# A fifth tile for gathered rows, and a second expert group's weights loaded over attention buffers

## The chip, the cores and the metric

One core of a Trainium2 chip runs the whole kernel in one launch. The metric is the device time of one execution in microseconds (us), as the median of the runs shown. Engines are named as the profile names them: PE (TensorE matmuls) and PEld (its weight loads), DVE (VectorE), ACT (ScalarE), POOL (GpSimd), SP (SyncE, which here only issues DMAs).

## What is computed

The reference is a small transformer layer for 16 samples (B = 16), cut here to what the text needs:

```python
h = concat([patches(x) @ W.T + b,                 # 16 image rows per sample
            layernorm(word[ids0] + pair[ids3, ids4] + npi[ids1] + posi[ids2]
                      + time2vec(age) + time2vec(delay))], axis=1)   # 512 text rows, 192 wide
h = h + nystrom_attention(layernorm(h))           # 12 heads, 64 landmarks
h = h + soft_moe(layernorm(h))                    # 64 experts, each 192 -> 768 -> 192
```

For every text row four table rows are fetched by index: word, npi, posi and one of 64 rows of a table of all (modality, segment) pairs.

## The kernel before, in words

The program is a series of blocks, each with a barrier at its end: `setup`, `landmarks`, `pseudo_inverse`, `attention`, `experts`, `combine`. Within a block each engine runs its own list of instructions, written out by hand, and waits on semaphores.

**Gathered rows.** The 512 text rows of a sample lie on 128 partitions in four tiles (TT = 4). The buffer `c.got` holds one sample: four tiles, four tables, 192 numbers. `gather_rows` (L254 to L260) issues 16 indirect DMAs on POOL's queue, one for each tile and table, each counted on `c.gathered`. The indices of the sample are first copied to `c.idx_b`, since an indirect DMA reads its indices from there. `setup` gathers sample 0.

`landmarks` (from L563) has one turn per sample. In a turn POOL runs `sum_rows(b)` (L626 to L637: three additions over 128x768 numbers and a small one, into `emb`) and then `gathers(b + 1)` (L618 to L624): the copy of the indices, a wait for it, a spare addition, and the 16 gathers. DVE runs two samples ahead: in its turn b it comes to `pair_rows(b + 2)` (L964 to L967), which waits for all 16 gathers of that sample and adds two tables to the two others in place. POOL's next `sum_rows` waits for `pair_rows`. Later in the turn DVE's `moments(0, b + 2)` (L969 on) waits for that sum. So pair_rows, sum, gathers and the landing of the gathers form a ring, once around per turn:

```python
            with gp.Fori(0, B - 1) as b:
                sum_rows(b)
                gathers(b + 1)
            sum_rows(B - 1)
```

On DVE the next instruction after `pair_rows` is `peak(2)`, a maximum over scores in PSUM (L1012); ACT's exponentials (L890) wait for it, and PE's scores and transposes (L701, L718) wait for ACT. DVE's first turns stand before the loop (from L1091): there `pair_rows(1)` comes right after `embed(0)`.

**Expert weights.** 64 experts are taken in 16 groups of four. A group has two loads of 2304 KB, `w1` (to 128 x 2 x 2304 numbers) and `w2` (to 128 x 4 x 6 x 192). `load_experts(i, u)` (L1902 to L1911) issues both on SP's queue, for group 2i + u into buffer u; a w1 buffer comes free when layer 1 of its group is done (`first`), a w2 buffer when layer 2 is done (`second`). Group 0 is loaded early in `attention` (its buffers 0 exist already). The buffers 1 are made after `attention`, in the room that its tiles leave; so group 1 is loaded at the start of `experts`. There SP loads w1 and then w2 of a group and stores the result of the group two before it (`store`, L1941 to L1944), in a loop over pairs of groups. PE runs `layer1` (L1979 to L1993), then `layer2` (L1995 to L2012: transposes through `hT`, then the matmuls with w2) of each group, in this order. After the last load SP issues the loads of `c.CT` (router rows for `combine`) and reads the stored results back (`results`, into V).

**Attention.** SP's list in `attention` is `load(b)` (a sample's `qb`), and `store(b)` (its `CT`, after PE's `eCT` of sample b and ACT's and DVE's copies). The tiles e1, kl, p1T, qb and zb take 5 x 768, 12 x 64, 6 x 528, 2 x 528 and 6 x 32 numbers per partition. Sample 15 is the last whose probabilities are computed (`probs4`, then `out_img`), in turn 14 of the block's turns 0 to 16.

## Time and profile before

| what | us |
|---|---|
| median of the 3 runs (1527.49 to 1534.92) | 1529.59 |
| the profiled execution, its own time | 1528.45 |
| span of its instructions, first to last | 1526.4 |
| PE, DVE, ACT, POOL busy in the span | 1229.5, 1018.1, 733.5, 466.0 |
| `landmarks`, from the first `pair_rows` of its loop to the last | 138 to 565 |
| `experts` | 1314 to 1500 |

The profiled execution is 1.14 us under the median; 2.05 us of it lie outside the span. In the rows a line such as L967 is a line of the kernel; "[2.61 <-DMA got...]" is the idle time of the engine before the instruction, and what ended it. "issue" is idle time that ends without a releaser that the profile shows. The chain that ended last holds only the last 26 us (the combine stage), so the stages before it are read from their own waits.

### The profile page before, as it was taken

To read this page: it belongs to the slowest core of one execution; us is meant where nothing else is said; L and a number is where in the kernel's file an instruction comes from. 1 tells how busy PE (TensorE), PEld (TensorE's weight loads), DVE (VectorE), ACT (ScalarE), POOL (GpSimd) and SP (SyncE) were. 2 spreads that over 40 slices of the span, in tenths; PEclk is the share of its full clock that TensorE was granted. 3 is DMA by queue.
4 is the path that set the end of the run, shared out by engine and by line. 5 is a ranking of instruction groups with operands and counts; after the bars stand their busy time and mean duration, and the time that the engine had idled before them with its cause. 6 is when DMAs were issued, how large, how long until landed. Compare 5 with 4: busy or idle time off the path is not lost. (4 is left out here: it accounts for less than half of the span.)

```text
span 1526.4 us, 36953 instructions
## 1 busy us (share of the span) xinstructions
PE 1229.5 (81%) x13672; PEld 884.9 (58%) x13672; DVE 1018.1 (67%) x2744; ACT 733.5 (48%) x1566; POOL 466.0 (31%) x528
## 2 busy tenths in 40 slices
PE   5119889879898889799998889898899886666775
PEld 3106667656676667599998445555556554333334
DVE  4847888879897876476655578878888886111115
ACT  2125667657676665354444455555555554201100
POOL 2367776667776660022200110111111100000000
PEclk9657999999999999899998899999999999798888
DMA  5012223222222220100000400000100000599997
GB/s 107 22 42 72 71 69 91 62 61 68 72 70 74 79 61 20 41 4 24 24 24 18 158 19 18 32 21 18 32 21 25 27 19 7 206 422 424 422 422 261
DMA packets 53189, 142.22 MB, mean 93 GB/s; under 512 B 8225, under 2 KB 30150, under 8 KB 48966
## 3 DMA queue, kind: packets, MB, share of 16 engines
q1 hardware_dynamic: 34902, 112.22, 19.5%
q0 software_dynamic: 12288, 25.18, 6.6%
q10 hardware_dynamic: 5920, 3.64, 0.8%
q8 instruction: 65, 1.06, 0.3%
q14 instruction: 14, 0.11, 0.0%
HBM read 118.94 MB, written 22.07 MB: 92 GB/s over the span
## 5 line engine op out<-in xcount | busy, mean ns | idle before, releaser
L701 PE MATMUL psum<-lm_k,lm_ql 128*128 128x64 f32 (+1 forms) x384 | 124.8, 457 | 30.1 <-ACT lm_p L890 30.1
L680 PE MATMUL psum<-lm_hnT,late_room 96*128 96x288 f32 (+1 forms) x384 | 105.4, 419 | 18.4 <-ACT lm_hnT L807 18.4
L701 PEld LDWEIGHTS psum<-lm_k,lm_ql 128*128 128x128 f32 x384 | 70.1, 205 | 84.4 <-issue 84.4
L890 ACT ACTIVATE lm_p<-psum,lm_small 128x576 f32<-128x576 f32 x96 | 70.9, 739 | 74.3 <-DVE lm_small L1012 72.8
L1446 PE MATMUL psum<-const,at_e 128*128 128x128 f32 x480 | 71.2, 286 | 36.5 <-ACT at_p1T L1624 32.4
L1629 ACT ACTIVATE at_e<-at_e 128x768 f32<-128x768 f32 (+1 forms) x80 | 67.0, 837 | 67.4 <-DVE at_e L1743 67.4
L680 PEld LDWEIGHTS psum<-lm_hnT,late_room 96*128 96x128 f32 x384 | 71.4, 196 | 34.7 <-issue 20.4
L2036 DVE COPY ex_hT<-psum 128x768 f32<-128x768 f32 x16 | 15.3, 958 | 110.4 <-PE psum L2003 110.4
L1742 DVE TENSOR_REDUCE at_neg<-psum 128x12 f32<-128x768 f32 (+1 forms) x80 | 75.8, 947 | 19.0 <-PE psum L1437 12.9
L1208 PE MATMUL psum<-pi_r,pi_q 64*64 64x80 f32 (+1 forms) x2304 | 83.9, 226 | 4.4 <-DVE pi_r L1260 4.3
L1227 ACT ACTIVATE pi_q<-psum 128x480 f32<-128x480 f32 x96 | 54.8, 571 | 65.8 <-PE psum L1201 65.8
L1012 DVE TENSOR_REDUCE lm_small<-psum 128x1 f32<-128x576 f32 x96 | 72.4, 755 | 21.0 <-PE psum L701 20.0
L1446 PEld LDWEIGHTS psum<-const,at_e 128*128 128x128 f32 x480 | 54.9, 144 | 54.2 <-ACT at_p1T L1624 44.6
L2026 ACT ACTIVATE ex_hs<-psum 128x768 f32<-128x768 f32 x16 | 13.0, 811 | 151.1 <-PE psum L1992 151.1
L1208 PEld LDWEIGHTS psum<-pi_r,pi_q 64*64 64x64 f32 x2304 | 80.1, 133 | 6.2 <-DVE pi_r L1260 6.2
L1624 ACT ACTIVATE at_p1T<-psum 128x256 f32<-128x256 f32 (+3 forms) x160 | 60.0, 426 | 48.9 <-PE psum L1446 48.9
L258 POOL DMA_INDIRECT got<-in_L_txt_npi_table,idx_b x64 | 71.6, 1119 | 23.3 <-issue 23.3
L1743 DVE TENSOR_TENSOR at_e<-psum,at_neg 128x768 f32<-128x768 f32 (+1 forms) x80 | 76.4, 955 | 2.8
L1401 POOL COPY h<-at_hw 128x768 f32 (+1 forms) x16 | 13.2, 823 | 200.2 <-DVE at_hw L1772 200.2
L258 POOL DMA_INDIRECT got<-modal_seg_table,idx_b x64 | 67.7, 1058 | 19.5 <-issue 19.5
L258 POOL DMA_INDIRECT got<-in_L_txt_word_table,idx_b x64 | 66.2, 1034 | 21.1 <-issue 18.6
L258 POOL DMA_INDIRECT got<-in_L_txt_posi_table,idx_b x64 | 63.2, 987 | 22.7 <-issue 22.7
(298 smaller groups left out, 3206.3 us busy)
## 6 DMA issues: line engine op xcount, KB each, us to landing
ex_w<-in_L_ffn_w SPq DMA_DIRECT2D x32, 2304.0 KB, 18.2
q_rows<-lm_q SPq DMA_DIRECT2D x16, 528.0 KB, 3.3
at_qb<-q_rows SPq DMA_DIRECT2D x16, 528.0 KB, 3.4
attn_rows<-lm_x SPq DMA_DIRECT2D x16, 192.0 KB, 3.4
pi_x_in<-attn_rows SPq DMA_DIRECT2D x16, 192.0 KB, 2.6
out<-h SPq DMA_DIRECT2D x16, 192.0 KB, 2.5
out<-h ACTq DMA_DIRECT2D x16, 192.0 KB, 2.5
router_rows<-at_CT SPq DMA_DIRECT2D x16, 132.0 KB, 2.3
```

The lines of the kernel that those rows point to most:

```text
L258: gp.indirect_dma_start(out=c.got[:, k, r, :], out_offset=None, in_=t[table] if table else c.pair_dram, in_offset=bass.IndirectOffsetOnAxi ...
L680: last = nc.tensor.matmul(ps[:, bank(product), 0:width], c.wT[:, e, lo:lo + P], hnT[:, e, c0:c0 + width], start=(e == 0), stop=(e == 1))
L701: last = nc.tensor.matmul(ps[:, bank(f"sim3_{p}") + c0 // 512, 0:n], ql[:, 2 * p:2 * p + 2, :], src[:, c0:c0 + n], start=True, stop=True)
L890: nc.scalar.activation(p3[:, p % 3, :], src, ACT.Exp, bias=small[:, 3, p:p + 1], accum_out=small[:, 4, p:p + 1]).then_inc(exp3, 1)
L1012: nc.vector.tensor_reduce(small[:, 3, p:p + 1], src, AX.X, ALU.max, negate=True).then_inc(max3, 1)
L1208: last = nc.tensor.matmul(bb[s][at, p, lo:EV], q[at, s, p, 0:M], r[at, s, p, lo:EV], start=True, stop=True)
L1227: nc.scalar.activation(q[:, s], a[s], ACT.Copy).then_inc(q_in[s], 1)
L1446: last = nc.tensor.transpose(out[:, P * p:P * p + P], e1[:, k, HW * p:HW * p + HW], c.ident)
L1624: return nc.scalar.activation(dst, src, ACT.Copy, scale=scale)
L1629: nc.scalar.activation(e1[0:n, k, :], e1[0:n, k, :], ACT.Exp).then_inc(exp_in, 1)
L1742: ch.link(nc.vector.tensor_reduce(neg[0:n, k % 2, :], src, AX.X, ALU.max, negate=True))
L1743: nc.vector.tensor_tensor(e1[0:n, k, :].rearrange("p (h m) -> p h m", m=M), src, neg[0:n, k % 2, :].unsqueeze(2).to_broadcast([n, NH, M]), ...
```

## The change

Gathered rows. `got` gets a fifth tile. An even sample lies in tiles 0 to 3, an odd one in tiles 1 to 4. While sample b is in four of them, the fifth is free, and one tile of sample b + 1 is gathered into it "ahead": tile 0 of an even sample, its last tile of an odd one. On POOL's queue a turn is now `sum_rows(b)`, 12 gathers of sample b + 1 (`gather_others`), then 4 gathers of sample b + 2 (`gather_ahead`) into the tile that sample b has left. The indices of two samples are held. `landed` is counted on two semaphores, and `pair_rows` waits for both. POOL's loop takes two samples in one pass.

Expert weights. There are three w1 buffers and two w2 buffers. Buffers 1 of both exist before `attention`, which puts its tiles e1 and kl into w1's and p1T, qb and zb into w2's. At the end of `attention` SP loads group 1 into them: w1 when `probs4` of sample 15 is done, w2 when `out_img` of it is. In `experts` SP's loop is written out; w1 runs one group further ahead than w2.

```diff
-                c.idx_b = sb("idx_b", [P, 4, TT], U32, where=two)
-                c.got = sb("got", [P, TT, 4, H], where=two)
+                c.idx_b = sb("idx_b", [P, 2, 4, TT], U32, where=two)
+                c.got = sb("got", [P, TT + 1, 4, H], where=two)
...
+AHEAD = [(0,), (TT - 1,)]
+OTHERS = [tuple(range(1, TT)), tuple(range(TT - 1))]
+AHEAD_IN, OTHERS_IN = 16 * 4, 16 * 4 * (TT - 1)
-def gather_rows(gp, c, t):
-    for k in range(TT):
+def gather_rows(gp, c, t, odd, tiles, landed):
+    for k in tiles:
...
-            gather_rows(gp, c, t)
+            gather_rows(gp, c, t, 0, AHEAD[0], c.ahead_in)
+            gather_rows(gp, c, t, 0, OTHERS[0], c.others_in)
+            gp.wait_ge(c.ahead_in, AHEAD_IN)
+            gather_rows(gp, c, t, 1, AHEAD[1], c.ahead_in)
...
+            def gather_others(b, odd):
                 nc.gpsimd.tensor_tensor(spare_p[:], c.const[:, 0:1], c.const[:, 0:1], ALU.add)
-                gather_rows(gp, c, t)
+                gather_rows(gp, c, t, odd, OTHERS[odd], c.others_in)
+            def gather_ahead(b, odd):
+                gp.wait_ge(c.ahead_in, b * AHEAD_IN)
+                nc.gpsimd.tensor_copy(c.idx_b[:, odd], c.idx[:, :, bass.ds(b * TT, TT)]).then_inc(gp_done, 1)
+                gp.wait_ge(gp_done, b - 1)
+                nc.gpsimd.tensor_tensor(spare_p[:], c.const[:, 0:1], c.const[:, 0:1], ALU.add)
+                gather_rows(gp, c, t, odd, AHEAD[odd], c.ahead_in)
...
-            with gp.Fori(0, B - 1) as b:
-                sum_rows(b)
-                gathers(b + 1)
-            sum_rows(B - 1)
+            with gp.Fori(0, B // 2 - 1) as pair:
+                for odd in range(2):
+                    b = 2 * pair + odd
+                    sum_rows(b, odd)
+                    gather_others(b + 1, 1 - odd)
+                    gather_ahead(b + 2, odd)
+            sum_rows(B - 2, 0)
+            gather_others(B - 1, 1)
+            sum_rows(B - 1, 1)
...
-                ve_.wait_ge(c.gathered, b * (16 * 4 * TT) + 16 * 4 * TT)
-                nc.vector.tensor_tensor(c.got[:, :, 0:2, :], c.got[:, :, 0:2, :], c.got[:, :, 2:4, :], ALU.add).then_inc(paired, 1)
+                ve_.wait_ge(c.ahead_in, b * AHEAD_IN + AHEAD_IN)
+                ve_.wait_ge(c.others_in, b * OTHERS_IN + OTHERS_IN)
+                rows = c.got[:, bass.ds(b % 2, TT)]
+                nc.vector.tensor_tensor(rows[:, :, 0:2, :], rows[:, :, 0:2, :], rows[:, :, 2:4, :], ALU.add).then_inc(paired, 1)
...
+    lent1 = c.w1[1][:].rearrange("p a f -> p (a f)")
+    lent2 = c.w2[1][:].rearrange("p n f d -> p (n f d)")
...
-            load_experts(sp, c, t, 0, 0)
+            load_first(sp, c, t, 0)
+            load_second(sp, c, t, 0)
             load(2)
             with sp.Fori(0, B - 3) as b:
                 load(b + 3)
                 store(b)
+            F_.wait_full(sp, "probs4", B - 1)
+            load_first(sp, c, t, 1)
             store(B - 3)
+            F_.wait_full(sp, "out_img", B - 1)
+            load_second(sp, c, t, 1)
             store(B - 2)
             store(B - 1)
...
-            load_experts(sp, c, t, 0, 1)
-            with sp.Fori(0, turns - 1) as i:
-                for u in range(2):
-                    load_experts(sp, c, t, i + 1, u)
-                    store(i, u)
+            load_first(sp, c, t, 2)
+            for g in range(2, GROUPS):
+                i, u = (g - 2) // 2, g % 2
+                if g + 1 < GROUPS:
+                    sp.wait_ge(first[u], ONE + i + 1)
+                    load_first(sp, c, t, g + 1)
+                sp.wait_ge(second[u], ONE + i + 1)
+                load_second(sp, c, t, g)
+                store(i, u)
```

`load_first(g)` issues w1 of group g into w1 buffer g % 3, `load_second(g)` w2 into w2 buffer g % 2, with the same source addresses and sizes as before. `layer1` waits for and reads w1 buffer g % 3.

## Rows read from the trace of the kernel before

**Rows 1.** Stretches: us, busy us of PE, PEld, DVE, ACT, POOL, PEclk, DMA share, GB/s
```profile
138.00:565.00 427.00, 380.30 (x2919) 284.18 (x2917) 358.69 (x924) 284.60 (x650) 298.29 (x286) 0.97 0.25 71
...
1340.00:1360.00 20.00, 12.59 (x204) 6.86 (x212) 2.63 (x4) 2.62 (x3) 0.73 (x4) 0.91 1.02 423
```

**Rows 2.** Waits of DVE from 138 to 566: us in total, times, longest
```profile
DVE got L967 <- DMA got<-modal_seg_table,idx_b: 24.5, 8, 5.7
```

**Rows 3.** Timeline of DVE: pair_rows (L967) and the instruction before one of them (L1007)
```profile
99.16 1.76 DVE L967 TENSOR_TENSOR got<-got 128x1536 f32<-128x1536 f32 x1 [14.30 <-DMA got<-modal_seg_table,idx_b]
...
137.96 1.76 DVE L967 TENSOR_TENSOR got<-got 128x1536 f32<-128x1536 f32 x1
...
432.23 1.76 DVE L967 TENSOR_TENSOR got<-got 128x1536 f32<-128x1536 f32 x1
...
462.27 0.16 DVE L1007 SCALAR_TENSOR_TENSOR lm_nshift<-lm_mv,lm_rstd 128x4 f32<-128x4 f32 x1
465.04 1.76 DVE L967 TENSOR_TENSOR got<-got 128x1536 f32<-128x1536 f32 x1 [2.61 <-DMA got<-modal_seg_table,idx_b]
...
496.79 1.76 DVE L967 TENSOR_TENSOR got<-got 128x1536 f32<-128x1536 f32 x1
...
564.63 1.76 DVE L967 TENSOR_TENSOR got<-got 128x1536 f32<-128x1536 f32 x1 [3.43 <-DMA got<-modal_seg_table,idx_b]
```

**Rows 4.** Stretches of 10 us after a pair_rows without and with a wait
```profile
432.20:442.00 9.80, 9.46 (x97) 6.89 (x99) 9.49 (x15) 6.19 (x16) 7.03 (x7) 1.00 0.11 42
...
465.00:475.00 10.00, 6.97 (x50) 4.79 (x49) 8.21 (x12) 5.00 (x11) 7.00 (x7) 0.83 0.00 0
```

**Rows 5.** Timeline of POOL in one turn: first and last addition, five of its 16 gathers
```profile
434.07 1.81 POOL L628 TENSOR_TENSOR lm_emb<-got 128x768 f32<-128x768 f32 x1 [3.88 <-DVE got L967]
...
439.86 0.20 POOL L636 TENSOR_TENSOR lm_emb<-lm_emb,late_room 128x4 f32<-128x4 f32 x1 [0.19 <-POOL lm_emb L634]
...
440.96 0.99 POOL L258 DMA_INDIRECT got<-in_L_txt_word_table,idx_b  x1 [0.26 <-issue]
...
452.79 2.51 POOL L258 DMA_INDIRECT got<-in_L_txt_npi_table,idx_b  x1 [0.30 <-issue]
...
456.85 0.94 POOL L258 DMA_INDIRECT got<-modal_seg_table,idx_b  x1 [0.30 <-issue]
...
461.85 0.94 POOL L258 DMA_INDIRECT got<-modal_seg_table,idx_b  x1 [0.30 <-issue]
```

**Rows 6.** Timeline of DVE in the same turn: moments of the sum, and fractions (L960)
```profile
442.05 1.13 DVE L972 BATCH_NORM_STATS2 lm_stats<-lm_emb 128x6 f32<-128x192 f32 x4
...
452.73 1.75 DVE L960 SCALAR_TENSOR_TENSOR lm_turns<-lm_whole,lm_turns 128x1536 f32<-128x1536 f32 x1
```

**Rows 7.** Timeline of POOL: a long idle time between two gathers (one of two such)
```profile
313.56 1.05 POOL L258 DMA_INDIRECT got<-in_L_txt_npi_table,idx_b  x1 [4.09 <-issue]
```

**Rows 8.** Instructions that touch ex_w: ns shortest/median/longest, first and last start
```profile
L1908 SPq MOVE ex_w<-in_L_ffn_w x14: 29/29/29, 1321.1 to 1467.0; - x14
```

**Rows 9.** Timeline at the end of attention: last probs of sample 15; CT copy of sample 14
```profile
1268.63 0.87 PE L1446 MATMUL psum<-const,at_e 128*128 128x128 f32 x6 [0.35 <-ACT at_p1T L1624]
...
1290.19 0.59 ACT L1624 ACTIVATE at_CT<-psum 64x512 f32<-64x512 f32 x1 [2.11 <-PE psum L1551]
```

**Rows 10.** Timeline at the end of experts: layers of groups 14 and 15, result, read-back
```profile
1479.93 3.76 PE L2011 MATMUL psum<-ex_w,ex_hT 128*32 128x192 f32 x48 [1.05 <-DVE ex_hT L2036]
...
1484.84 2.64 PE L1992 MATMUL psum<-ex_w,ex_xg 64*32 64x384 f32 x48 [1.15 <-DMA ex_w<-in_L_ffn_w]
...
1491.28 2.16 PE L2011 MATMUL psum<-ex_w,ex_hT 128*32 128x192 f32 x48 [1.05 <-DVE ex_hT L2036]
...
1493.50 0.36 DVE L2039 COPY ex_ys<-psum 128x192 f32<-128x192 f32 x1 [2.28 <-PE psum L2011]
...
1499.46 0.31 SPq L1935 DMA_DIRECT2D V<-expert_rows  x1
```

**Rows 11.** DMA issues of the page: count, KB each, median us to landing
```profile
router_rows<-at_CT SPq DMA_DIRECT2D x16, 132.0 KB, 2.3
```

More of the change, by code:

```diff
@@ L232, in build @@
                 pseudo_inverse(nc, c, lambda n, s, d=F32: sb("pi_" + n, s, d, work), sem)
-        names = ("w1_in", "w2_in", "first", "second")
-        c.w1_in, c.w2_in, c.first, c.second = ([sem(f"ex_{n}_{u}") for u in range(2)] for n in names)
+        names = ("w2_in", "first", "second")
+        c.w2_in, c.first, c.second = ([sem(f"ex_{n}_{u}") for u in range(2)] for n in names)
+        c.w1_in = [sem(f"ex_w1_in_{u}") for u in range(3)]
         c.b1, c.b1_in = sb("ex_b1", [P, F]), sem("ex_b1_in")
@@ L241, in build @@
         c.ct_in, c.b2_in, c.y_in = sem("co_ct_in"), sem("co_b2_in"), sem("co_y_in")
-        c.w1 = [sb("ex_w1_0", [P, G // 2, 3 * F])]
-        c.w2 = [sb("ex_w2_0", [P, G, FC, H])]
+        c.w1 = [sb(f"ex_w1_{u}", [P, G // 2, 3 * F]) for u in range(2)]
+        c.w2 = [sb(f"ex_w2_{u}", [P, G, FC, H]) for u in range(2)]
         with ExitStack() as work:
             attention(nc, c, t, lambda n, s, d=F32: sb("at_" + n, s, d, work), sem)
-        c.w1.append(sb("ex_w1_1", [P, G // 2, 3 * F]))
-        c.w2.append(sb("ex_w2_1", [P, G, FC, H]))
+        c.w1.append(sb("ex_w1_2", [P, G // 2, 3 * F]))
         with ExitStack() as work:
@@ L1404, in _ @@
             keys(0)
[L1405 removed]
+            ch.link(nc.gpsimd.memset(zb, 0.0))
             values(0)
@@ L1899, with load_first, load_second @@
 GROUPS = NE // G
-def load_experts(sp, c, t, i, u):
-    e0 = i * (2 * G) + G * u
-    if not isinstance(i, int):
-        sp.wait_ge(c.first[u], ONE + i)
-    pairs = t["L0_ffn_w1"][bass.ds(e0, G)].rearrange("(a q) r h -> a (q r) h", q=2)
-    sp.dma_start(c.w1[u][:], pairs.rearrange("a (p k) h -> p a (k h)", k=3)).then_inc(c.w1_in[u], 16)
-    if not isinstance(i, int):
-        sp.wait_ge(c.second[u], ONE + i)
-    sp.dma_start(c.w2[u][:], t["L0_ffn_w2"][bass.ds(e0, G)].rearrange("n (p c) d -> p n c d", c=FC)).then_inc(c.w2_in[u], 16)
+def load_first(sp, c, t, g):
+    pairs = t["L0_ffn_w1"][G * g:G * g + G].rearrange("(a q) r h -> a (q r) h", q=2)
+    sp.dma_start(c.w1[g % 3][:], pairs.rearrange("a (p k) h -> p a (k h)", k=3)).then_inc(c.w1_in[g % 3], 16)
+def load_second(sp, c, t, g):
+    sp.dma_start(c.w2[g % 2][:], t["L0_ffn_w2"][G * g:G * g + G].rearrange("n (p c) d -> p n c d", c=FC)).then_inc(c.w2_in[g % 2], 16)
 def experts(nc, c, t, sb, sem):
@@ L1924, in experts @@
     names = ("xg_in", "gelu", "turned", "turned_in", "ys_in", "ys_out")
-    w1_in, w2_in, first, second = c.w1_in, c.w2_in, c.first, c.second
+    first, second, w2_in = c.first, c.second, c.w2_in
     xg_in, gelu, turned, turned_in, ys_in, ys_out = ([sem(f"ex_{n}_{u}") for u in range(2)] for n in names)
@@ L1979, in layer1 @@
             def layer1(i, u):
-                te.wait_ge(w1_in[u], i * 16 + 16)
+                g3 = 2 * i + u
+                te.wait_ge(c.w1_in[g3 % 3], 16 * (g3 // 3 + 1))
                 te.wait_ge(xg_in[u], 2 * i + 2)
@@ L1988, in layer1 @@
                                 x = xg[rows, u, k, a, :] if k < 3 else pick[rows, u, a, :]
-                                w = w1[u][rows, a, F * k:F * k + F] if k < 3 else c.b1[rows, :]
+                                w = w1[g3 % 3][rows, a, F * k:F * k + F] if k < 3 else c.b1[rows, :]
                                 w = w.rearrange("p (n s c) -> p s n c", s=2, c=3)[:, part]
```

39 lines of the change are left out of this document (19 added, 20 removed).

## The prediction

> **What bounds the kernel now.** I read the page first (no engine is full over the whole span), then stretches by stage. In `landmarks` PE is busy for 380.3 and DVE for 358.7 of 427 us; in `experts` the DMA engines are full at 423 GB/s while PE has 12.6 of 20 us [rows 1]. The change touches these two stages, with a different limit in each.
>
> In `landmarks` I then read what ended DVE's waits. The largest is `pair_rows` for the last gather: 24.5 us in 8 waits [rows 2]. DVE's timeline shows what they cost. From 432.23, a turn that starts with no such wait, DVE is done with the instruction ahead of the next `pair_rows` at 462.27 + 0.16 = 462.43, so a turn of its own work is 30.2 us. There it stands until 465.04, the wait of 2.61. The turn after that waits for no gather but takes 31.75 us, up to 496.79 [rows 3]. The reason is PE's clock: after a `pair_rows` without wait the granted clock is 1.00 (2.4 GHz); after one with a wait, in which PE too runs dry, it is 0.83 on average over ten us, a mixture with 1.2 GHz [rows 4]. This is 1.55 us behind a wait, on top of the wait.
>
> The wait itself is the ring pair_rows, sum, gathers, landing. POOL's additions start at 434.07, the first gather at 440.96, the last ends at 462.79 [rows 5]; its data are there 2.25 us later (465.04). So 16 gathers stand one after another on the path, 5.00 us for four (456.85 to 461.85).
>
> **The change part by part, `landmarks`.**
>
> *Four gathers leave the path.* Without the copy of the indices ahead of them (0.27 us less), the twelfth gather ends at 456.85 + 0.94 - 0.27 = 457.5 [rows 5], lands at 459.8, and DVE comes at 462.43 [rows 3]: 2.7 us to spare. From 137.96 to 564.63 are 13 turns, 426.7 us; at 30.2 they take 392.6. **Gain 34.1 us** (24.5 of waits, 9.6 of slow turns behind them). The wait of 3.43 before the last `pair_rows` has its slow turn behind 564.63: **1.55** more.
>
> *The start of the stage.* `pair_rows(1)` waits 14.30 us [rows 3] and what follows it in DVE's and ACT's lists comes after it. Twelve instead of sixteen gathers bring it 5.0 us earlier. POOL's four gathers ahead then end near 97.5 (99.16 less the landing of 2.25, and 0.6 of added work), 1.6 us after `pair_rows(1)`; the sum starts 1.84 behind `pair_rows` in any turn (432.23 to 434.07). **Gain 5.0.** In `setup` four gathers more are issued on POOL, 5 us; POOL has nothing else in its list until `pair_rows(0)`: nothing.
>
> *What is late next.* POOL's turn today is 434.07 to 462.79, 28.7 us. It gets a second spare addition and a wait, 0.6 us: 29.3, free at 463.4, where the next sum can start at 464.3. The last gather ahead then starts at 462.45, at the very place of `pair_rows`. What such a meeting costs shows in the gather of 452.79: it took 2.51 instead of 0.94 because it met the DVE instruction of 452.73, which like `pair_rows` has two SBUF inputs of 1536 columns [rows 5, 6]. But a gather held by `pair_rows` ends some 0.8 us after it (452.79 + 2.51 against 452.73 + 1.75), so the sum is 0.7 late and doesn't get later from turn to turn. DVE needs the sum at 442.05, and it is there at 440.06 [rows 5, 6]: 2.0 us cover it. If this cover were gone, each us goes to DVE's turn. I take nothing, and keep 0 to 1.5 us a turn.
>
> The Trainium skill (SBUF — State Buffer, "SBUF: two separate sides") speaks against the change here: DVE with two SBUF inputs and a GpSimd operation share a port pair that whoever comes first locks, and the other blocks fully. By it DVE's `pair_rows` could also be held by a gather, up to 0.94 us in each of 13 turns, and the sum would be 12 us smaller (1495). The DVE instruction of 452.73 took 1.75 with gathers around it and `pair_rows` 1.76 with POOL idle [rows 3, 6], so on DVE's side the trace shows no hold; I stay with zero.
>
> *DVE's list.* `pair_rows` gets a second wait and a buffer offset from b % 2: some ten register instructions. No row shows DVE's; on SP one is 29 ns [rows 8]. Lower bound 0, hidden behind the 0.16 us instructions ahead; upper bound 0.4 us a turn; a gain is excluded, since DVE only gets more to do. I take 0.2: **minus 2.6.**
>
> *POOL's stray stalls.* Twice a gather starts some 4 us late with nothing that releases it (4.09 in the row) [rows 7]. Such a stall exceeds the 2.7 us to spare by 1.4. Bounds 0 to 5.6 each (all of it and a slow turn); I take 1.5 for each of two: **minus 3.0.**
>
> **`experts`.**
>
> *Two loads fewer.* At 423 GB/s [rows 1] the 4.72 MB of group 1 take 11.15 us, and the queue stays full, because w1 of a group is now asked for two layers earlier than it is needed. So the last w2, which I place at 1490.4 (5.6 us after w1 of group 15, on which PE waits until 1484.84), lands at 1479.3.
>
> *The end of the chain.* The order is new: w2 of group 14 is now the last load but one, and lands 5.6 us earlier, at 1473.7. PE must run layer 2 of group 14 (2.16 us at full clock, 3.76 at half, which I take, since it has waited) and then all of layer 1 to layer 2 of group 15 (1484.84 to 1491.28: 6.44) [rows 10]. Layer 2 of group 15 starts at 1483.9 instead of 1491.28: 7.4 us gained, or 9.0 at full clock. Its result is stored into a queue that is still busy today: 1493.86 to 1499.46, 5.6 us [rows 10]. After the change the CT loads and read-backs (2.6 MB, 6.2 us) are through at 1485.5, and the result comes at 1486.5; a store of its kind on a free queue lands in 2.3 [rows 11]. That is 3.1 more. **Gain 10.5.**
>
> *Attention's end.* The two loads, 11.2 us of DMA, start near 1269.5 [rows 9] and fall into the last turns. `store(13)` on SP, due some 2 us later, now stands behind the first, and its data behind 5.6 us of transfer. ACT and DVE wait for it only when they write `CT` again, at 1290.19 [rows 9], so 10 us hide it. Nothing; if that cover were gone, 5.6 us. The tiles in other buffers have the same sizes: nothing.
>
> **Sum.** 34.1 + 1.55 + 5.0 - 2.6 - 3.0 + 10.5 = 45.5 us, from the profiled execution's 1528.45 (1.14 under the median shown): **1483 us.** With each term at its end: gains 28 to 53, hence 1475 to 1500 for this case.
>
> **Rivals.**
>
> A. *POOL becomes the bound.* 29.3 of 30.2 us is thin. If one gather more is held per turn by 1.57 (2.51 against 0.94 [rows 5]), POOL's turn is 30.9; with two 32.4. Then each `pair_rows` finds its gathers but the sum is late: 13 x 0.7 = 9 or 13 x 2.2 = 29 us are given back. I take 19: 1502. For it: POOL has never before run gathers beside `pair_rows`. Against it: the hold ends with `pair_rows`, as above. Chance 0.14.
>
> B. *`experts` gives nothing*, because PE's order (layer 2 of a group before layer 1 of the next) makes it late, or SP's list gets blocked: 1483 + 10.5 = 1493.5. For it: layer 2 of group 14 ahead of everything of group 15. Against it: PE has 12.6 of 20 us to do [rows 1]. Chance 0.09.
>
> C. *The ring is not shortened.* The change doesn't do what it says, say because the landing of 2.25 grows with a second run of gathers behind it: only `experts` and half of the start pay, 1528.45 - 10.5 - 2.5 = 1515, and about 1522 if `experts` gives less as well. Against it: gathers come 1.25 us apart and land at 2.25 already now. Chance 0.06.
>
> D. *Slower: POOL stalls in its longer loop.* One pass of POOL's loop is now two turns long. The stall of 4.09 [rows 7] is idle time of POOL with no releaser, twice in the stage; if the length of the loop is behind it, and it comes in every turn and a second one in every other turn, POOL's turn is 29.3 + 4.09 + 2.05 = 35.4 and 13 x 5.2 = 68 us go back: 1551. It decides from 34.3 us a turn, that is 5.0 us of stall (1483 + 13 x 4.1 = 1536). Against it: the two stalls lie at different gathers of their turns, so no place in the code causes them. Chance 0.05. The Trainium skill (Runtime: NRT & Kernel Launch, "Instruction fetch mechanics") says that a taken branch to a place outside the two pages held costs a fetch before execution goes on; by that rule there would be one stall per pass, none in most if the loop fits, and no run here shows POOL's pages.
>
> **How the numbers follow.** Forecast 0.66. A measurement of this kernel tells some 0.5% (7.6 us) from no change. Faster by more: forecast, A, B and half of C, with a little taken off for what I can't see, 0.91. Within it: the rest of C and the mild part of D, 0.05. Slower: D's strong part, 0.04. The range 1475 to 1500 holds nearly all of the forecast (0.63), B (0.09) and the milder half of A (0.07).
>
> **What would show it.** Right: no wait of DVE's L967 for a gather between 138 and 565, or only one or two; 30.2 to 30.5 us from one `pair_rows` to the next, all alike; PEclk 1.00 behind each; `pair_rows(1)` near 94; 28 instead of 30 weight loads in `experts` and that stage some 10 us shorter; `attention` as long as before. Wrong: DVE waiting at L972 for POOL's sum (A), POOL without idle time; turns still at 32 (C); long "issue" gaps in POOL once per pass (D); the DMA share under 1 in `experts`, or PE waiting on ACT and DVE there more than on DMA (B).

## The result, and the profile of the changed kernel

The changed kernel takes 1485.07 us in the median of four runs (1474.5 to 1490.96), the kernel before 1531.97 in the same comparison: a ratio of 0.9689, with a 95% interval of 0.9626 to 0.9751. The profiled execution took 1483.79 us, 44.66 less than that of before.

**Landmarks.** Stretches of the changed kernel, columns as in [rows 1]: the stage, and ten us behind two calls of `pair_rows`.

```profile
138.00:565.00 427.00, 397.92 (x3136) 298.90 (x3137) 382.01 (x989) 302.98 (x702) 295.36 (x297) 1.00 0.26 71
...
408.80:418.80 10.00, 9.28 (x104) 6.86 (x102) 9.66 (x15) 6.25 (x15) 7.13 (x7) 1.00 0.10 32
439.30:449.30 10.00, 9.29 (x104) 6.83 (x102) 9.65 (x15) 6.28 (x15) 7.14 (x7) 1.00 0.09 31
```

The granted clock is 1.00 over the whole stage (0.97 in [rows 1]) and over the ten us behind every `pair_rows`, of which two are shown; the 0.83 of [rows 4] is gone. DVE's waits from 134 to 530, us in total, times, longest:

```profile
DVE lm_xr L1008 <- ACT lm_rstd L845: 16.6, 13, 1.4
DVE got L990 <- issue: 4.2, 13, 0.3
```

The wait for the last gather, 24.5 us in [rows 2], has vanished. New is 0.32 us ahead of each of 13 `pair_rows` (now L990) with nothing that releases it. The first line is one that both kernels have: DVE waits 1.28 us per turn for ACT's root. DVE's timeline, which answers to [rows 3]:

```profile
93.48 1.76 DVE L990 TENSOR_TENSOR got<-got 128x1536 f32<-128x1536 f32 x1 [8.12 <-DMA got<-modal_seg_table,idx_b]
...
97.96 2.46 DVE L1030 SCALAR_TENSOR_TENSOR lm_nshift<-lm_mv,lm_rstd 128x4 f32<-128x4 f32 x1
...
134.66 1.76 DVE L990 TENSOR_TENSOR got<-got  x1 [0.33 <-issue]
...
378.31 1.76 DVE L990 TENSOR_TENSOR got<-got  x1 [0.32 <-issue]
...
408.79 1.76 DVE L990 TENSOR_TENSOR got<-got  x1 [0.33 <-issue]
```

Read the distance from 378.31 to 408.79: 30.48 us. Twelve of the 13 turns lie between 30.41 and 30.48, the last is 29.96, together 395.49 (134.66 to 530.15) instead of 426.67. Read also the second line: an instruction on 128x4 elements takes 2.46 us here, and 0.16 to 0.18 in every other turn. This was not forecast, and comes back below. POOL's timeline in the turn of 378.31, which answers to [rows 5]:

```profile
380.15 1.80 POOL L644 TENSOR_TENSOR lm_emb<-got 128x768 f32<-128x768 f32 x1 [2.66 <-DVE got L990]
...
386.74 0.96 POOL L263 DMA_INDIRECT got<-in_L_txt_word_table,idx_b  x1 [0.32 <-issue]
...
399.99 1.36 POOL L263 DMA_INDIRECT got<-in_L_txt_posi_table,idx_b  x1 [0.30 <-issue]
401.66 0.94 POOL L263 DMA_INDIRECT got<-modal_seg_table,idx_b  x1 [0.30 <-issue]
...
407.03 0.94 POOL L263 DMA_INDIRECT got<-modal_seg_table,idx_b  x1 [0.30 <-issue]
410.62 1.81 POOL L644 TENSOR_TENSOR lm_emb<-got 128x768 f32<-128x768 f32 x1 [2.65 <-DVE got L990]
```

The last gather ahead ends at 407.97, 0.8 us before the `pair_rows` of 408.79, so the two don't meet. POOL works 27.8 us of the turn and idles 2.65.

**Experts.** The end of the stage in PE's timeline, and SP's last read-back, answering to [rows 10]:

```profile
1439.34 3.44 PE L2046 MATMUL psum<-ex_w,ex_hT 128*32 128x192 f32 x48 [2.06 <-issue]
1442.70 2.65 PE L2027 MATMUL psum<-ex_w,ex_xg 64*32 64x384 f32 x48
...
1449.14 3.65 PE L2046 MATMUL psum<-ex_w,ex_hT 128*32 128x192 f32 x48 [1.05 <-DVE ex_hT L2071]
```

```profile
1454.98 0.29 SPq L1965 DMA_DIRECT2D V<-expert_rows  x1
```

Layer 2 of group 15 (1449.14) waits 1.05 us, for DVE's turned copy, so it comes behind PE's own list. It runs at half clock: the granted clock is 0.60 from 1449 to 1453, and it takes 3.65 us instead of 2.16. Layer 2 of group 14 (1439.34) waits 2.06 us, 1.0 longer than a turned copy takes; the profile names no releaser, and that it waits for its weights is inferred from its list, which holds nothing else that is late.

**Where the time went**, for all kernels, in us of their profiled executions. Start: from `pair_rows(0)` to `pair_rows(2)`. Turns: from there to `pair_rows(15)`. Middle: on to attention's last store (rest of `landmarks`, `pseudo_inverse`, `attention`). Experts: on to the last read-back.

| kernel | start | 13 turns | middle | experts | one run or median |
|---|---|---|---|---|---|
| before | 70.8 | 426.7 | 747.3 | 187.5 | 1528.45 (profiled) |
| changed | 67.0 | 395.5 | 747.2 | 177.6 | 1483.79 (profiled) |
| gather_part | 67.1 | 395.4 | 745.8 | 187.3 | 1493.19 (4 runs) |
| weights_part | 70.9 | 427.1 | 743.8 | 176.6 | 1521.85 (10 runs) |
| fewer_gathers | 64.3 | 393.2 | 752.7 | 187.5 | 1493.52 |
| pool_plus9 | 66.8 | 401.4 | 741.7 | 176.8 | 1482.48 |
| pool_plus20 | 70.4 | 416.6 | 749.2 | 177.9 | 1510.89 |
| sum_after_shift | 64.4 | 395.4 | 743.7 | 177.9 | 1479.17 |
| late_group1 | 66.8 | 395.3 | 753.7 | 188.4 | 1500.25 |
| two_w1 | 67.2 | 395.4 | 744.1 | 182.8 | 1486.98 |
| hoisted_waits | 64.1 | 393.8 | 746.2 | 177.5 | 1478.51 |
| layer1_first | 67.0 | 395.3 | 750.3 | 178.3 | 1487.44 |
| combined | 59.9 | 393.8 | 748.5 | 178.5 | 1476.38 (6 runs) |
| two_edits | 60.1 | 394.0 | 742.3 | 177.3 | 1472.82 (5 runs) |

Look down the columns of the 13 turns and of the middle. Turns of the same code agree within 0.4 us from run to run. The middle, which is the same work everywhere, moves between 741.7 and 753.7. A single whole time therefore says little about an edit of a few us, and the stage's own column says much more. The start is less steady than the turns: `hoisted_waits` shows below how PE's clock alone moved it by 2.9.

### The profile page after: what moved, and what is told of

Its sections match the earlier page's. It is cut to its first block and busy times, and to the rows that moved or that the text cites. A ratio compares the mean times of both kernels' runs of the same rounds, so it can differ in the third digit from the quotient of the medians.

```text
span 1481.8 us, 36885 instructions
## 1 busy us (share of the span) xinstructions
PE 1218.2 (82%) x13672; PEld 882.6 (60%) x13672; DVE 1019.0 (69%) x2744; ACT 732.3 (49%) x1566; POOL 464.5 (31%) x542
## 3 DMA queue, kind: packets, MB, share of 16 engines
q8 instruction: 65, 1.06, 0.3%
## 5 line engine op out<-in xcount | busy, mean ns | idle before, releaser
L722 PE MATMUL psum<-lm_k,lm_ql 128*128 128x64 f32 (+1 forms) x384 | 116.1, 432 | 9.6 <-ACT lm_p L911 9.6
L1477 PE MATMUL psum<-const,ex_w 128*128 128x128 f32 x480 | 72.0, 289 | 36.4 <-ACT ex_w L1655 32.4
L722 PEld LDWEIGHTS psum<-lm_k,lm_ql 128*128 128x128 f32 x384 | 65.8, 193 | 59.3 <-issue 59.3
L1660 ACT ACTIVATE ex_w<-ex_w 128x768 f32<-128x768 f32 (+1 forms) x80 | 67.0, 838 | 68.0 <-DVE ex_w L1774 68.0
L911 ACT ACTIVATE lm_p<-psum,lm_small 128x576 f32<-128x576 f32 x96 | 70.8, 738 | 50.3 <-DVE lm_small L1035 48.8
L1477 PEld LDWEIGHTS psum<-const,ex_w 128*128 128x128 f32 x480 | 55.6, 146 | 54.0 <-ACT ex_w L1655 44.7
L1655 ACT ACTIVATE ex_w<-psum 128x256 f32<-128x256 f32 (+3 forms) x160 | 59.9, 425 | 49.2 <-PE psum L1477 49.2
L1035 DVE TENSOR_REDUCE lm_small<-psum 128x1 f32<-128x576 f32 x96 | 72.4, 755 | 11.8 <-PE psum L722 10.9
L1774 DVE TENSOR_TENSOR ex_w<-psum,at_neg 128x768 f32<-128x768 f32 (+1 forms) x80 | 76.4, 955 | 2.8
L2046 PE MATMUL psum<-ex_w,ex_hT 128*32 128x192 f32 x768 | 48.7, 420 | 35.7 <-issue 28.8
L263 POOL DMA_INDIRECT got<-in_L_txt_word_table,idx_b x64 | 66.8, 1044 | 18.9 <-issue 14.0
L263 POOL DMA_INDIRECT got<-in_L_txt_npi_table,idx_b x64 | 65.4, 1021 | 21.6 <-issue 21.6
```

What stands on the lines that cost most here:

```text
L263: gp.indirect_dma_start(out=c.got[:, odd + k, r, :], out_offset=None, in_=t[table] if table else c.pair_dram, in_offset=bass.IndirectOffse ...
L722: last = nc.tensor.matmul(ps[:, bank(f"sim3_{p}") + c0 // 512, 0:n], ql[:, 2 * p:2 * p + 2, :], src[:, c0:c0 + n], start=True, stop=True)
L911: nc.scalar.activation(p3[:, p % 3, :], src, ACT.Exp, bias=small[:, 3, p:p + 1], accum_out=small[:, 4, p:p + 1]).then_inc(exp3, 1)
L1035: nc.vector.tensor_reduce(small[:, 3, p:p + 1], src, AX.X, ALU.max, negate=True).then_inc(max3, 1)
L1477: last = nc.tensor.transpose(out[:, P * p:P * p + P], e1[:, k, HW * p:HW * p + HW], c.ident)
L1655: return nc.scalar.activation(dst, src, ACT.Copy, scale=scale)
```

## The experiments

**The two parts alone.** Each kernel is the kernel before with one half of the diff.

> The kernel before with the gather part alone: five tiles, two index sets, four gathers ahead; the experts' weights as before. My theory: the two parts don't touch each other, so this keeps all of the landmarks gain and none of the experts gain: 13 turns of 30.4 to 30.5 us (395.5 in all), pair_rows(2) 3.3 us earlier than before, the experts stage (from its first weight load to the last read-back) 184 us as before: about 1494 us, 34.5 below before. Rival: the attention stage, whose work tiles lie in other buffers in the changed kernel, gave part of the gain; then this is 1496 or more while its landmarks stage is as fast.

Measured: a ratio of 0.9755 (0.9714 to 0.9796), median 1493.19, 13 turns 395.4, experts 187.3.

> The kernel before with the weights part alone: group 1 loaded in the last turns of attention, three w1 buffers; the gathers as before. My theory: experts 174 us instead of 184, everything else as before: about 1518.5 us. Rival: in the changed kernel the two early loads cost attention a little that is hidden in its shorter total; then attention is longer here and the whole is above 1520.

Measured: 0.9943 (0.9922 to 0.9964), experts 176.6, 10.9 shorter (the last layer 2 ran at full clock here, 2.16 us, and at half, 3.65, in the changed kernel). The parts add: 3.7 and 31.3 us from the one in start and turns, 10.9 from the other in experts, and neither shows in the stage of the other. The median of the ten runs, 1521.85, is above the 1520 that the rival named, and only 7.7 below before. But the middle of the profiled execution is 743.8, no longer than the 747.3 of before. If the early loads cost attention something, it is less than what the middle varies by.

**The ring of gathers, by itself.** The edit gathers three tiles instead of four in every turn but the first, in the kernel before:

```diff
-                gather_rows(gp, c, t)
+                gather_rows(gp, c, t, TT - 1)
...
-                ve_.wait_ge(c.gathered, b * (16 * 4 * TT) + 16 * 4 * TT)
+                ve_.wait_ge(c.gathered, b * (16 * 4 * (TT - 1)) + 16 * 4 * TT)
```

> The kernel before, which leaves out the four gathers of the last tile in every turn but the first (their rows stay those of turn 0); one tile of indices and the old order otherwise. It takes four gathers off the ring without the fifth tile, without gathers ahead and without the second wait. My theory: the gathers on the path were all of the landmarks loss, so DVE waits for none of them and 13 turns take 392 to 394 us (30.15 to 30.3 each), 2 to 4 us less than the changed kernel's 395.5; the difference is the register work ahead of pair_rows (0.32 a turn). Rival: the changed kernel's 30.4 a turn comes from gathers beside DVE's work (port) and not from registers; then this kernel, with the gathers in the same places, also takes 30.4 a turn.

This kernel leaves rows out and does less work than the layer needs; it serves for its times alone. Measured: eleven turns of 30.11 to 30.13 us, the last of 30.00, and one of 31.84, at whose end `pair_rows` waited. Its row in DVE's timeline, and the ten us behind it (us, PE's busy time and matmuls, PEclk, DMA share, GB/s):

```profile
373.80 1.76 DVE L967 TENSOR_TENSOR got<-got 128x1536 f32<-128x1536 f32 x1 [1.79 <-DMA got<-modal_seg_table,idx_b]
```

```profile
373.80:383.80 10.00, 7.82 (x95) 1.00 0.00 0
```

Two things follow. Four gathers off the ring are the whole gain of the turns: 13 x 30.12 = 391.6 instead of 426.7, 35.1 us. The changed kernel's turns are 0.35 longer, which is the 0.32 ahead of `pair_rows`, so the four gathers ahead cost DVE's turn nothing. And the wait of 1.79 left PE's clock at 1.00, and the next turn was 30.12, where a wait of 2.61 was followed by 0.83 and a turn of 31.75 [rows 3, 4]. That the shorter wait is the reason doesn't follow; the last section has a wait of 2.62 that left the clock at 1.00 as well.

**The registers ahead of `pair_rows`.** DVE's two waits are written a few instructions earlier, into the 1.28 us in which it waits for ACT's root:

```diff
                 ch(nc.vector.tensor_scalar(var[:, w, :], mv[:, w, :, 1], EPS[w], None, ALU.add))
+                found = beside() if beside else None
                 ve_.wait_ge(rooted[w], b + 1)
...
-                if following:
+                if second:
+                    pair_rows(b + 2, shift_mean(b + 1, lambda: rows_in(b + 2)))
+                elif following:
                     shift_mean(b + 1)
-                if second:
-                    pair_rows(b + 2)
```

> The changed kernel, but DVE's two waits for the gathered rows and their registers stand a few instructions earlier, where DVE waits 1.26 us for ACT's root in every turn anyway; only the buffer offset of pair_rows (one register operation of 0.15 and one of 0.04 us in the trace) stays ahead of it. If the 0.32 us of idle time ahead of pair_rows are these registers, a turn takes 30.2 to 30.35 us instead of 30.47, 13 turns are 1.5 to 3.5 us shorter. If that idle time is a semaphore's latency, or the offset alone, nothing changes (30.47).

Measured: twelve turns of 30.26 to 30.35 and a last of 29.98, 393.82 in all, 1.7 less, and no idle time left that the profile counts:

```profile
404.28 0.16 DVE L1037 SCALAR_TENSOR_TENSOR lm_nshift<-lm_mv,lm_rstd 128x4 f32<-128x4 f32 x1
404.58 1.76 DVE L995 TENSOR_TENSOR got<-got  x1
```

From the one start to the other are 0.30 us instead of the 0.49 of 408.30 and 408.79 in the changed kernel. Of the 0.30, two register instructions of DVE for the buffer offset take 0.155 and 0.040 us; both are still there in all 13 turns, while the two of 0.046 for the waits have moved. In the last call, which stands outside the loop and needs none of them, the two starts are 0.08 apart (530.07 and 530.15 in the changed kernel). The start of this run is 2.9 shorter for another reason: from 122 to 126 the granted clock was 1.00 here and 0.50 in the changed kernel, and PE was through with its matmuls of L774 and L722 of turn 0 2.8 us earlier (the eight of L722 alone took 2.33 us instead of 3.96).

**How much room POOL has.** Small copies between the additions and the gathers lengthen POOL's turn:

```diff
+                for n in range(MORE):
+                    nc.gpsimd.tensor_copy(more_p[:, 16 * n:16 * n + 16], c.const[:, 0:16])
                 gather_rows(gp, c, t, odd, OTHERS[odd], c.others_in)
```

> The changed kernel with nine more small copies (0.205 us each, 1.85 us in all) on POOL in every turn, between the additions and the gathers. POOL's turn goes from 27.8 to 29.7 of 30.5 us and the last two gathers ahead then lie where pair_rows is. My theory (a gather held by pair_rows ends right behind it, and DVE needs the sum 2.0 us later than it comes): the turn stays within 0.15 us of 30.5, so nothing in all. Rival A of the prediction (a gather more held by 1.57 puts POOL's turn over DVE's): 29.7 + 1.6 = 31.3 a turn, 13 x 0.8 = 10 us slower, with DVE waiting for POOL's sum. A lock that also holds pair_rows would show as a pair_rows longer than 1.76.

My theory fell. The nine copies take only 1.28 us in a row, 1.44 with the step to the next gather, and yet twelve of the turns are 30.85 to 30.97 us, 0.45 longer, 5.9 in all. POOL's timeline of one turn, and the line of DVE that shows where it lost the time:

```profile
384.77 1.83 POOL L647 TENSOR_TENSOR lm_emb<-got 128x768 f32<-128x768 f32 x1
...
388.56 1.82 POOL L653 TENSOR_TENSOR lm_emb<-lm_emb,lm_whole 128x768 f32<-128x768 f32 x1
...
390.99 1.28 POOL L632 COPY lm_more<-const 128x16 f32<-128x16 f32 x9
...
401.86 2.51 POOL L263 DMA_INDIRECT got<-modal_seg_table,idx_b  x1 [0.30 <-issue]
...
412.54 1.83 POOL L263 DMA_INDIRECT got<-in_L_txt_posi_table,idx_b  x1 [0.30 <-issue]
414.68 0.95 POOL L263 DMA_INDIRECT got<-modal_seg_table,idx_b  x1 [0.30 <-issue]
415.65 1.82 POOL L647 TENSOR_TENSOR lm_emb<-got 128x768 f32<-128x768 f32 x1
```

```profile
389.52 1.07 DVE L976 SCALAR_TENSOR_TENSOR lm_turns<-late_room 128x192 f32<-128x192 f32 x1
```

From one first addition to the next are 30.88 us, and POOL never waits for `pair_rows` any more: it is the bound. That is 3.06 more than the 27.82 that POOL works in the changed kernel: the 2.65 us of room are used up, and 0.41 beyond. The copies make 1.06 of it, because 0.3 of their 1.44 were idle time ahead of the first gather. A gather that `pair_rows` holds makes 0.88 (1.83 instead of 0.95, at 412.54). The twelve gathers before take 1.08 more, most of it the one that meets DVE's large instruction fully (2.51 at 401.86; in the changed kernel the meeting falls between two gathers, 1.18 and 1.36). DVE waits for no semaphore of POOL. What it loses, it loses in the last line: that instruction took 0.41 in the changed kernel, where it came behind POOL's last large addition; here the addition of 388.56 is still running, to 390.38, and DVE's instruction ends at 390.59. `pair_rows` itself took 1.75 or 1.76 in all 16 turns.

> The changed kernel with twenty more small copies (4.1 us) on POOL in every turn. POOL's turn would be 27.8 + 4.1 = 31.9 us, over DVE's 30.5: POOL becomes the bound, 13 x 1.4 = 18 us slower at least, up to 35 if a gather held by pair_rows (1.57) comes on top, and DVE waits in moments for the sum. If it stayed under 5 us, POOL's turn would not be what I take it for.

Measured: 416.6 us in the turns, 21.1 more, 32.04 each, within what was expected, though the twenty copies too took less (2.92 us), and DVE waits in another place than I had written: `pair_rows` waits for gathers (2.0 to 2.3 us, six times), the moments don't wait for the sum. The ten us behind the first such wait, columns as in the last stretch:

```profile
200.37:210.37 10.00, 7.52 (x55) 0.83 0.13 33
```

After five of the six waits the clock is 0.83 over these ten us, after the one of 2.09 (at 265.04) it is 1.00.

**The 2.46 us of nshift.** POOL's first addition of the odd turns waits for it:

```diff
                 gp.wait_ge(paired, b + 1)
+                if odd:
+                    gp.wait_ge(moments_in, b)
```

> The changed kernel, but POOL's first addition of every odd turn also waits until DVE's nshift of the turn before is done (which in all turns but turn 1 comes ahead of pair_rows anyway). In the changed kernel nshift of turn 0 took 2.46 us instead of 0.16 and ended with POOL's first addition. If that addition held it (two operands in SBUF each), nshift takes 0.16 here, POOL's addition starts as before (98.6, it has the gathers ahead of it to issue), ACT's normalisation starts 2.3 us earlier (98.2 instead of 100.45) and pair_rows(2) comes near 132.4 instead of 134.66. If nshift was held by something else (the gather ahead of it, or a semaphore), it stays at 2.4 or the addition is merely pushed behind it with nothing gained.

The timelines of DVE, POOL and ACT around it, in this kernel:

```profile
98.10 0.16 DVE L1032 SCALAR_TENSOR_TENSOR lm_nshift<-lm_mv,lm_rstd 128x4 f32<-128x4 f32 x1
```

```profile
97.75 0.95 POOL L263 DMA_INDIRECT got<-modal_seg_table,idx_b  x1 [0.30 <-issue]
98.72 1.81 POOL L646 TENSOR_TENSOR lm_emb<-got 128x768 f32<-128x768 f32 x1
```

```profile
98.29 1.86 ACT L858 ACTIVATE lm_hn<-lm_hm,lm_nshift,lm_rstd 128x192 f32<-128x192 f32 x4 [0.82 <-DVE lm_nshift L1032]
```

All as the first theory has it: nshift takes 0.16 beside the same gather, the addition starts where it did, ACT comes at 98.29 instead of 100.45, and `pair_rows(2)` at 132.19 instead of 134.66. So POOL's addition had held DVE's instruction, and the gather ahead of it had not. One thing stays open: in the changed kernel the profile has nshift start at 97.96 and the addition at 98.57, so the starts don't show how the later one could hold the earlier.

**What the weights part is made of.** In the first kernel group 1 is loaded in `experts`; in the second there are two w1 buffers, and group g waits for layer 1 of group g - 2.

```diff
-            F_.wait_full(sp, "probs4", B - 1)
-            load_first(sp, c, t, 1)
             store(B - 3)
-            F_.wait_full(sp, "out_img", B - 1)
-            load_second(sp, c, t, 1)
...
+            load_first(sp, c, t, 1)
+            load_second(sp, c, t, 1)
             load_first(sp, c, t, 2)
```

> The changed kernel, but the two loads of group 1 are issued first thing in the experts stage, not in the last turns of attention; three w1 buffers stay. If two loads fewer are the gain (11.15 us at 423 GB/s), experts is 184 to 185 us again, 10 to 11 longer than in the changed kernel. If the third w1 buffer is part of it (the queue is asked earlier and stays fuller), it is 178 to 182.

Measured: experts 188.4, 10.8 longer (185.0 from the first weight load, which is how the 184 to 185 were counted). The two loads are the gain.

```diff
-            load_first(sp, c, t, 2)
             for g in range(2, GROUPS):
...
-                if g + 1 < GROUPS:
-                    sp.wait_ge(first[u], ONE + i + 1)
-                    load_first(sp, c, t, g + 1)
+                sp.wait_ge(first[u], ONE + i + 1)
+                load_first(sp, c, t, g)
```

> The changed kernel with two w1 buffers instead of three, so w1 of a group is asked for when layer 1 of the group two before it is done; group 1 is still loaded early. If two loads fewer are the whole gain and the queue was full before already, experts stays at 174 to 175 us. If the third buffer is needed, as I wrote (w1 asked two layers earlier so that the queue stays full), experts is 177 us or more and DMA engines show idle shares between the loads.

From the first weight load to the last read-back this kernel takes 173.7 us, as short as the changed one. But that yardstick starts late: the queue stands idle before its first load. SP's timeline of the kernel with two buffers, then of the changed kernel, from attention's last store:

```profile
1274.63 0.47 SPq L1383 DMA_DIRECT2D router_rows<-at_CT  x1
1283.70 0.38 SPq L1935 DMA_DIRECT2D ex_w<-in_L_ffn_w  x1
```

```profile
1277.38 0.47 SPq L1384 DMA_DIRECT2D router_rows<-at_CT  x1
1280.77 6.09 SPq L1936 DMA_DIRECT2D ex_w<-in_L_ffn_w  x2
```

9.1 us against 3.4. With both buffers full, the load of group 2 waits for layer 1 of group 0, and in the stretch from 1279 to 1283 the DMA engines move 4 GB/s:

```profile
1279.00:1283.00 4.00, 3.97 (x57) 1.56 (x64) 0.00 (x0) 0.00 (x0) 0.39 (x2) 0.61 0.01 4
```

Counted from the store the stage is 182.8, 5.2 longer. So both are needed: loading group 1 early saves 11 us of transfer, and without the third buffer half of that is lost again while the queue has nothing to fetch.

**The end of `experts`.** Layer 1 of the next group goes ahead of layer 2 on PE:

```diff
-            for i in range(turns):
-                for u in range(2):
-                    layer1(i, u)
-                    layer2(i, u)
+            layer1(0, 0)
+            for g in range(GROUPS):
+                if g + 1 < GROUPS:
+                    layer1((g + 1) // 2, (g + 1) % 2)
+                layer2(g // 2, g % 2)
```

> The changed kernel with PE's list in experts changed: layer 1 of the next group ahead of layer 2 of a group. In the changed kernel layer 2 of group 15 starts at 1449.14 behind DVE's turned copy, not behind a load, and 9.8 us after layer 2 of group 14, while its weights should be there at about 1444.9 (5.6 behind the group before). If PE's order sets the end, layer 2 of group 15 starts 3 to 4.2 us earlier and the stage (from attention's last store to the last read-back, 177.6) ends 2 to 4 us earlier. If the loads set it, less than 1.

Experts 178.3: nothing gained. The last layer 2 now starts 2.78 us behind the transposes ahead of it:

```profile
1446.12 0.95 PE L2038 MATMUL psum<-const,ex_hs 128*128 128x128 f32 x6
1449.86 2.99 PE L2046 MATMUL psum<-ex_w,ex_hT 128*32 128x192 f32 x48 [2.78 <-issue]
```

The turned copy takes 1.05 of these in the changed kernel; I put the rest down to the weights, which the profile doesn't name. Counted from attention's last store, this layer 2 starts at 170.6, 1.2 earlier than in the changed kernel (171.8), and its result is stored 1.8 earlier (174.0 against 175.9). Two things take that back. Early in the stage the queue runs short, since layer 2 of group 0, which frees a w2 buffer, stands behind layer 1 of group 1 here. The second ten us behind attention's last store, in the changed kernel and here:

```profile
1287.38:1297.38 10.00, 7.41 (x124) 4.06 (x124) 1.83 (x3) 2.09 (x2) 0.44 (x2) 1.00 1.00 406
```

```profile
1289.24:1299.24 10.00, 8.95 (x168) 4.18 (x153) 1.32 (x2) 2.21 (x4) 0.44 (x2) 1.00 0.90 328
```

The 78 GB/s that are missing for ten us are 1.8 us of transfer at 423. SP issues the last w2 2.1 us later (156.7 against 154.6) and the first read-backs 2.9 later (170.9 against 168.0). The last store then comes closer behind them, and takes 4.25 us until the last read-back can go. In the changed kernel, from 1453.25 to 1454.98, it is 1.73. The rows of the changed kernel and of this one:

```profile
1453.25 0.34 SPq L1973 DMA_DIRECT2D expert_rows<-ex_ys  x1
```

```profile
1453.27 0.34 SPq L1973 DMA_DIRECT2D expert_rows<-ex_ys  x1
...
1457.52 0.29 SPq L1965 DMA_DIRECT2D V<-expert_rows  x1
```

So this run doesn't show that the loads set the end of the changed kernel: there PE's list came last, and what the new order won on PE it lost on the queue. No row shows when the last weights land in the changed kernel, so my 1444.9 stays an estimate.

**A better version.** The start of `landmarks` holds one thing that neither kernel needs: DVE waits for the gathers of turn 1 with moments of turn 0 behind it in its list, which don't need them.

```diff
             embed(0)
-            pair_rows(1)
             moments(1, 0, hm)
             shift_mean(0)
+            pair_rows(1)
```

> The changed kernel with three more edits: the waits hoisted, layer 1 first, and at the start of landmarks DVE's moments and nshift of turn 0 ahead of pair_rows(1), which waits 8.12 us for its gathers (they don't need its rows). By my reading ACT's normalisation of turn 0 then starts near 88.5 instead of 100.45, POOL's second addition no longer waits 5.6 us for the sine, moments of turn 1 come near 104.8 instead of 111.6, and pair_rows(2) near 126 to 128 instead of 134.66; nshift takes 0.16. With 2 us from the waits and 3 from experts: 12 us below the changed kernel, about 1473 us in the median. If pair_rows(2) waits for its gathers at 134 again, the start gives nothing and it is 1480.

Measured: 0.9647 (0.9623 to 0.9672), median 1476.38, 3 us above what was expected. The start is 59.9 instead of 67.0, with `pair_rows(2)` within its range; the PE edit, which was to give 3 us, gave nothing.

```profile
126.40 1.76 DVE L995 TENSOR_TENSOR got<-got  x1
```

> The combined kernel without its PE edit: layer 2 of a group ahead of layer 1 of the next again, the waits hoisted, DVE's moments and nshift of turn 0 ahead of pair_rows(1). If the PE edit gives nothing because the loads set the end of experts, the stage is 177.6 us again from attention's last store to the last read-back (178.6 in the combined kernel), the landmarks stage as in the combined kernel (33.98 us from pair_rows(1) to pair_rows(2), 13 turns of 30.3): the median lies within 3 us of the combined kernel's 1476.4. If the edit gave 3 us that a slower clock hid in the profiled execution, this is 1479 or more.

Measured: 0.9629 (0.9604 to 0.9654), median 1472.82; start 60.1, turns 394.0, experts 177.3. It is the fastest kernel of the study, and against the changed kernel's stages it saves 6.9 + 1.5 + 0.3 = 8.7 us. The intervals don't tell it apart from the kernel with the PE edit; in `experts` it is 1.2 shorter.

## Why the prediction came out

The main mechanisms were right, and the sum of 45.5 stands against 44.66. That it is within 1 us is in part luck, since some terms were mis-sized and cancel: the turns gave 31.2 where the sum has 28.5 (34.1 - 2.6 - 3.0), and the start, `experts`, the slow turn and `setup` together gave some 3.8 less than it has.

- *Four gathers leave the path*: 34.1 predicted. The turn of DVE's own work is 30.12, not 30.2 (kernel with fewer gathers), so the term is 35.1.
- *The slow turn behind the last wait*: 1.55. From `pair_rows(15)` to the write of V in that turn, before took 14.98 and the changed kernel 13.31: 1.67. The prediction read from one wait that a slow turn follows; six of the seven waits ahead of it in the stage had one, and the wait of 2.62 at 170.81 had none (last section). The 9.6 in the sum come from the whole stage, so they hold.
- *DVE's list*: 0.2 us a turn taken, 0 to 0.4 bounded; measured 0.32, that is 4.2 us instead of 2.6. I took the register work for ten instructions that 0.16 us would partly cover. The trace has four that matter, 0.046 twice for the waits and 0.155 and 0.040 for the offset, and nothing covers them. Hoisting the waits gave back 0.13 a turn.
- *POOL's stray stalls*: 3.0 taken, 0 measured. The step that failed is that two stalls of some 4 us come again and outlast what POOL has to spare: one of 2.24 came, and POOL's idle time covers it (1.40 of 2.65 is left in that turn, which takes 30.44). The stalls go by the number of gathers, not by turns (last section).
- *POOL's thin slack*: taken as nothing, and it was nothing, but for another reason than given. I placed the last gather ahead at the very place of `pair_rows`; POOL's turn was 27.8 instead of 29.3 and they did not meet. Of the 1.5, 0.6 is the added work, which cost nothing in all: what it adds between the two runs of gathers (0.63 instead of 0.30) has gone ahead of the first (0.59 instead of 0.90). The other 0.9 are two gathers that share the meeting with DVE's large instruction (1.18 and 1.36) where one had it alone (2.51 [rows 5]). The step "a gather held by `pair_rows` ends behind it, so the sum doesn't get later from turn to turn" is refuted by the kernel with nine copies: 1.06 us more of POOL made it the bound, because two gathers were then held for longer as well. Rival A names that mechanism; it priced 0.7 us a turn at the mild end, and 0.45 came. The changed kernel lies 1.1 us from it or less.
- *The start of the stage*: 5.0 predicted, 3.8 measured from `pair_rows(0)` to `pair_rows(2)`. `pair_rows(1)` came 6.2 us earlier against `pair_rows(0)`, and 2.4 of that was lost behind it. The step that failed is "on DVE's side the trace shows no hold": I had read gathers alone, and the four gathers ahead moved POOL's next addition onto nshift. The trace of before has a hold by additions too, which the prediction doesn't use (L952, last section). The Trainium skill (SBUF — State Buffer, "SBUF: two separate sides") restricts its rule for a DVE operation with two SBUF inputs to GpSimd operations that read SBUF; the prediction gave it without that restriction. By that rule an addition holds DVE; the trace agrees, with 2.46 us instead of 0.16. I had weighed it for gathers, which held DVE in no turn.
- *`experts`*: 10.5 predicted, 9.9 measured from either yardstick (184.1 to 174.2, 187.5 to 177.6). Two loads fewer and the order of the end are as worked out: counted from attention's last store, layer 2 of group 15 starts 7.6 us earlier (171.8 instead of 179.3), where 7.4 were taken. The term that was mis-sized is the 3.1 behind it. From the last result to the last read-back it took 1.75 us instead of 5.6, but the last layer 2 itself ran at half clock, 3.65 instead of 2.16, which the sum has at nothing: 2.3 were left. That the last weights land 5.6 us behind those before, no row shows. "The queue stays full" holds only with the third buffer, worth 5.2.
- *Attention's end*: nothing, and the middle is 747.3 and 747.2.
- Rival C fell with the turns of 30.47, rival D with POOL's idle times: 2.24 us is the longest between two gathers in the stage, once, and none comes once per pass. Rival B, that `experts` gives nothing, fell with the 9.9.

The measured terms, from the table: 3.8 + 31.2 + 0.1 + 9.9 = 45.0, less 0.5 in `setup`, where `pair_rows(0)` starts at 67.65 instead of 67.14, is 44.5 of the 44.66. (In all kernels of the table it starts between 66.5 and 68.9, so the 0.5 need not be the four gathers more.) The 1.67 of the slow turn is inside the middle and was given back in it, well within what the middle varies by.

## What to carry to other kernels

Work out which instruction of a loop waits last and count what stands one after another in front of it: taking four of sixteen gathers off that ring gave the whole term, the clock's part included, because the engine that waited was starving a third one. When a slack is thin, test it by adding work, not by arguing: 1.1 us more on POOL turned a free engine into the bound. And compare stages, not whole times, when an edit is worth less than the spread of the stages that it doesn't touch.

## What the runs showed that was not expected

**Additions on POOL hold DVE; gathers don't, but are held by it.** Eight instructions of L973 took 5.82 us in the changed kernel at 105.87, beside POOL's second and third addition, and 2.72 in the fastest kernel, where no addition runs beside them. The kernel before shows it as well, beside the additions of 109.39 and 111.40:

```profile
109.25 5.82 DVE L952 SCALAR_TENSOR_TENSOR lm_turns<-late_room 128x192 f32<-128x192 f32 x8 [5.46 <-ACT lm_whole L817]
```

A gather that meets `pair_rows` or L981 alone takes 1.8 to 2.5 us instead of 0.94; where two share the meeting, they take 1.2 to 1.4 each. `pair_rows` took 1.75 to 1.79 and L981 1.74 to 1.76 in every turn of every run.

**POOL's long stall comes at a fixed number of gathers.** The kernel before, the one with the weights part and the one with fewer gathers all show it before the 130th gather of the run (4.0 to 4.5 us), though that gather belongs to turn 8 (counted from 0) in the first two and to turn 10 in the third, 47.7 us later; before the 243rd the first two have another of some 3.5. In all kernels with five tiles and no added copies it is 2.23 or 2.24, before the 134th; with nine copies a turn it is 1.49, before the 134th too, and with twenty there is none. Since `setup` gathers 16 with four tiles and 20 with five, it is the 114th gather of `landmarks` in all that show it. The rows of the kernel with fewer gathers, to be set beside [rows 7], and of the changed kernel:

```profile
361.30 0.95 POOL L258 DMA_INDIRECT got<-in_L_txt_npi_table,idx_b  x1 [4.47 <-issue]
```

```profile
298.62 0.94 POOL L263 DMA_INDIRECT got<-in_L_txt_npi_table,idx_b  x1 [2.24 <-issue]
```

Why it is tied to the count, and why it shrinks, no run here tells.

**PE's clock.** Behind a wait of DVE the granted clock over ten us was either 1.00 or lower, mostly 0.83, a mixture of 2.4 and 1.2 GHz, and the length of the wait doesn't sort the two. It stayed at 1.00 behind 1.79 (fewer gathers) and 2.09 (twenty copies, at 265.04), and in the kernel before behind 2.62:

```profile
170.81 1.76 DVE L967 TENSOR_TENSOR got<-got 128x1536 f32<-128x1536 f32 x1 [2.62 <-DMA got<-modal_seg_table,idx_b]
```

```profile
170.81:180.81 10.00, 6.94 (x88) 5.01 (x86) 9.68 (x15) 6.24 (x15) 7.02 (x7) 1.00 0.00 0
```

It was 0.83 behind 2.04 and 2.05 (twenty copies) and behind 2.45 to 2.61 (before). What decides, no run here shows. Where it fell in the kernel before, the turn behind the wait has 31.6 to 32.1 us of its own; behind the wait of 2.62 it has 30.2 (32.81 less the next wait of 2.60).
